# ScalarE's order changed in a conv and mixture-of-experts kernel: seeds of the inverse root and the negated maximum ahead of TensorE's turn, pooling matmuls one chunk later

### Which function is being tuned?

```python
x = x + conv(ln_c(x), w)           # x: (16, 128, 128, 128) f32
                                   # conv: gram = X X^T / N per image, y = gram X, out = w y
t = tokens(x)                      # (16, 16384, 128)
t = t + ffn(ln_t(t), gate_w, gate_b, weight1, weight2)

def ffn(x, ...):                   # E = 64 experts, H = 512, K = 8
    logits = x @ gate_w.T + gate_b
    probs = softmax(logits, axis=1)                 # over the tokens of an image
    topv, topi = top_k(probs per expert, 8)
    pooled = einsum('bked,bke->bed', x[topi], topv) # weighted sum of the 8 tokens
    out = gelu([pooled, 1] @ weight1) then [.., 1] @ weight2
    return zeros.at[topi].add(topv * out)           # scatter to the chosen tokens
```

### What does the change do?

ScalarE now begins a step that is not a border step with the normalisation of four tiles and with the seeds (`seed`), which stood behind two copies of TensorE's banks; the softmax comes before the normalisation of the next chunk's first half instead of behind it. The negated maximum, an input of the softmax, is made by ScalarE and no longer by GpSimd. The pooling matmuls of an image (`pool_rows`) and the copy of their result move from the step before a border step, behind the gram matmuls, into the border step, ahead of the second group of transposes; the gathers and what follows them are one step later too. The waits that keep the shared bank GM safe are moved with them.

```diff
--- before.py
+++ after.py
@@ -16,10 +16,10 @@
 RP = 20
 FIRST = -AHEAD
 PICK = 18
-FETCH = 32
-TAKEN = 40
-TURN = 47
-LATE_FETCH = {B - 3: NCH - NG, B - 2: NCH - 7}
+FETCH = 33
+TAKEN = 41
+TURN = 48
+LATE_FETCH = {B - 3: NCH - NG + 1, B - 2: NCH - 7}
 LATE_TAKEN = {B - 3: NCH - 11, B - 2: NCH - 2, B - 1: NCH + 11}
 LATE_TURN = {B - 3: NCH - 8, B - 2: NCH + 1, B - 1: NCH + 14}
 LAST = NCH + 14
@@ -372,11 +372,6 @@
                 settle(pool.tensor_scalar(wk[:, 3, 8:w], wk[:, 1, 8:w], 4.0 / C, 4.0e-5, ALU.mult, ALU.add))
                 pool.tensor_tensor(vv[:, s, 0:w], sq, part, ALU.add).then_inc(v_ready, 1)
 
-            def negate_max(a):
-                pool.wait_ge(max_ready, a + 1)
-                pool.tensor_scalar(negm[:, a % 2:a % 2 + 1], cand[:, (a // NG) % 2, a % NG, 0:1], -1.0, 1.0,
-                                   ALU.mult, ALU.mult).then_inc(negm_ready, 1)
-
             def root(t):
 
                 w, s = chain_width(t), t % 3
@@ -430,8 +425,6 @@
                     root(t - 1)
                 if has_after(t - 1):
                     scale_x2(t - 1, 0)
-                if has_after(t - 3):
-                    negate_max(t - 3)
                 if has_after(t - 1):
                     scale_x2(t - 1, 1)
                 for b in range(B):
@@ -515,6 +508,9 @@
 
             def softmax_part(a):
 
+                act.wait_ge(max_ready, a + 1)
+                act.activation(negm[:, a % 2:a % 2 + 1], cand[:, (a // NG) % 2, a % NG, 0:1], ACT.Copy, scale=-1.0
+                               ).then_inc(negm_ready, 1)
                 act.wait_ge(negm_ready, a + 1)
                 act.wait_ge(index_ready, a + 1)
                 act.activation(LG[:, :], LG[:, :], ACT.Exp, bias=negm[:, a % 2:a % 2 + 1],
@@ -527,27 +523,33 @@
 
             for t in range(FIRST, LAST + 1):
                 u, a = t + AHEAD, t - 2
+                border = has_after(t) and t % NG == 0
+                if not border and NG <= t + GRAM < NCH:
+                    norm_z(t + GRAM, 1, (0, 1, 2, 3))
+                if not border and has_chain(t - 1):
+                    seed(t - 1)
                 if has_after(a):
                     copy_x2(a, 0)
-                if has_after(t) and t % NG == 0:
+                if border:
                     act.wait_ge(bt_done, t // NG + 1)
                     act.activation(BT[:, :], GM[:, 128:256], ACT.Copy).then_inc(bt_copied, 1)
                 if u < NCH:
                     copy_xT(u, 0)
-                if NG <= t + GRAM < NCH:
-                    norm_z(t + GRAM, 1, (0, 1))
-                if has_chain(t - 1):
+                if border and has_chain(t - 1):
                     seed(t - 1)
-                if NG <= t + GRAM < NCH:
-                    norm_z(t + GRAM, 1, (2, 3))
+                if border and NG <= t + GRAM < NCH:
+                    norm_z(t + GRAM, 1, (0, 1, 2, 3))
                 if has_after(a):
                     copy_x2(a, 1)
+                for b in range(B):
+                    if t == turned_at(b):
+                        copy_pooled(b)
                 if u < NCH:
                     copy_xT(u, 1)
+                if has_after(t - 3):
+                    softmax_part(t - 3)
                 if 0 <= t + GRAM + 1 < NCH:
                     norm_z(t + GRAM + 1, 0, (0, 1, 2, 3))
-                if has_after(t - 3):
-                    softmax_part(t - 3)
                 b = at(t, PICK + 2)
                 if b is not None:
                     act.wait_ge(shift_ready, b + 1)
@@ -556,13 +558,8 @@
                                    bias=nb[:, 0:1]).then_inc(em_ready, 1)
                 if t >= -1 and (t + 1) % NG == 0 and (t + 1) // NG < B:
                     act.wait_ge(gram_done, t + GRAM + 1)
-                    if at(t, TURN) is not None:
-                        act.wait_ge(pool_rows_done, at(t, TURN) + 1)
                     act.activation(gram[:, :], GM[:, 0:128], ACT.Copy, scale=1.0 / N, accum_out=grow[:, 0:1]
                                    ).then_inc(gram_copied, 1)
-                for b in range(B):
-                    if t == turned_at(b):
-                        copy_pooled(b)
 
             act.preload_act_table_set("gelu_and_others")
             for s in range(RY):
@@ -903,6 +900,7 @@
                     pe.wait_ge(z_ready[0], v + 1)
                 if v % NG == 0 and h == 0 and v:
                     pe.wait_ge(bt_copied, v // NG)
+                    pe.wait_ge(pooled_ready, pos0(v // NG - 3))
                 for i in range(4 * h, 4 * h + 4):
                     z = zT[:, v % 2, i, :]
                     ins = pe.matmul(GM[:, 0:128], z, z, start=(v % NG == 0 and i == 0), stop=(v % NG == NG - 1 and i == 7))
@@ -927,7 +925,6 @@
 
             def matrix(i):
                 pe.wait_ge(gram_copied, i + 1)
-                pe.wait_ge(pooled_ready, pos0(i - 2))
                 pe.matmul(GM[:, 128:256], gram[:, :], convT[:, :], start=True, stop=False)
                 pe.matmul(GM[:, 128:256], grow[:, 0:1].to_broadcast([128, 128]), convN[:, :], start=False, stop=True
                           ).then_inc(bt_done, 1)
@@ -948,17 +945,17 @@
                     xT_tiles(u, 0)
                 if has_after(a):
                     x2_back(a, 1)
-                if u < NCH:
-                    xT_tiles(u, 1)
                 if has_after(t) and late:
                     conv(t, 0)
                     conv(t, 1)
+                for b in range(B):
+                    if t == turned_at(b):
+                        pool_rows(b)
+                if u < NCH:
+                    xT_tiles(u, 1)
                 if 0 <= v < NCH:
                     gram_tiles(v, 0)
                     gram_tiles(v, 1)
-                for b in range(B):
-                    if t == turned_at(b):
-                        pool_rows(b)
 
             pe.wait_ge(b_loaded, 48)
             pe.wait_ge(w1p_ready, 1)
```

### What does the profiler show before the change?

How to read it: one execution, slowest core, us unless ns; L and a number is a source line. 1 busy time by engine, 2 the same in 40 slices (tenths; PEclk the granted TensorE clock), 3 DMA queues, 4 the chain that set the end, 5 groups by cost and what they waited for, 6 DMA issues and landing times.

```text
span 2920.3 us, 57475 instructions
## 1 busy us (share of the span) xinstructions
PE 2208.6 (76%) x16934; PEld 1859.2 (64%) x16934; DVE 2227.4 (76%) x8402; ACT 1588.0 (54%) x4456; POOL 1796.1 (62%) x5628
## 2 busy tenths in 40 slices
PE   7989899989899898998989989866443445544445
PEld 6777777777777777777777777754233344544445
DVE  6889999999999999999999999976443445534432
ACT  6777777777777777777777777732211121211212
POOL 5666777777777777777777777787603443324410
PEclk9999999999999999999999999997776776767767
DMA  4444444444444444444444444343559999999999
GB/s 153 147 142 136 148 133 152 139 144 143 141 143 142 143 143 145 141 140 144 143 141 147 138 144 142 133 149 120 195 200 372 390 396 384 407 393 383 407 388 413
DMA packets 211529, 606.00 MB, mean 208 GB/s; under 512 B 20240, under 2 KB 22608, under 8 KB 178320
## 3 DMA queue, kind: packets, MB, share of 16 engines
q1 hardware_dynamic: 181520, 442.90, 43.0%
q10 hardware_dynamic: 17408, 134.22, 11.3%
q0 software_dynamic: 12288, 25.19, 2.6%
HBM read 324.31 MB, written 277.94 MB: 206 GB/s over the span
## 4 chain that ended last, share of the span: by engine, by line
POOL 24%; PE 22%; DMA 20%; ACT 19%; issue 10%; DVE 3%; SPq 2%; POOLq 0%; ACTq 0%; DVEq 0%
POOL z L398 12%; PE bank L916 9%; DMA Y<-row_scratch 8%; ACT bank L520 6%; PE bank L886 5%; DMA out_dram<-Y 5%; ACT zT L511 5%; ACT Y L489 5%; PE bank L878 2%; DMA tok_scratch<-G,RU_all 2%; POOL wk L387 2%; POOL pr L391 2%; ACT p L503 2%; POOL wk L386 2%; DMA tok_scratch<-zT,RU_all 2%
## 5 line engine op out<-in xcount | busy, mean ns | idle before, releaser
L398 POOL TENSOR_SCALAR z<-Y,pr 128x128 f32<-128x128 f32 x2048 | 733.3, 375 | 26.6 <-POOL pr L391 0.4
L511 ACT ACTIVATE zT<-Y,pr 128x128 f32<-128x128 f32 x1984 | 653.4, 393 | 13.5 <-POOL pr L391 13.3
L908 PE MATMUL bank<-zT 128*128 128x128 f32 x4096 | 560.8, 282 | 121.7 <-ACT zT L511 121.7
L638 DVE SCALAR_TENSOR_TENSOR Y<-bank,pr,Y 128x128 f32<-128x128 f32 x2048 | 571.0, 341 | 50.8 <-PE bank L878 40.3
L908 PEld LDWEIGHTS bank<-zT 128*128 128x128 f32 x4096 | 494.4, 192 | 168.4 <-ACT zT L511 168.4
L495 ACT ACTIVATE x2c<-bank 128x512 f32<-128x512 f32 x512 | 299.8, 586 | 482.6 <-PE bank L886 482.6
L1029 PE MATMUL bank<-ident,X 128*128 128x128 f32 x2048 | 297.6, 316 | 348.5 <-DVE Y L859 130.2
L1029 PEld LDWEIGHTS bank<-ident,X 128*128 128x128 f32 x2048 | 280.7, 166 | 365.4 <-DVE Y L859 133.4
L878 PE MATMUL bank<-BT,X 128*128 128x128 f32 x4096 | 505.5, 278 | 1.1 <-DVE Y L638 1.1
L878 PEld LDWEIGHTS bank<-BT,X 128*128 128x128 f32 x4096 | 484.4, 195 | 1.7 <-DVE Y L638 1.5
L597 ACT ACTIVATE Y<-bank 128x512 f32<-128x512 f32 x256 | 143.2, 599 | 608.7 <-PE bank L1029 390.9
(11 more groups left out here) (134 smaller groups left out, 2363.9 us busy)
## 6 DMA issues: line engine op xcount, KB each, us to landing
X<-in_x_dram SPq DMA_DIRECT2D x256, 512.0 KB, 4.1
tok_scratch<-Y SPq DMA_DIRECT2D x256, 512.0 KB, 3.2
X<-tok_scratch SPq DMA_DIRECT2D x64, 2048.0 KB, 17.9
out_dram<-Y ACTq DMA_DIRECT2D x64, 2048.0 KB
X<-in_L_ffn_weight_dram SPq DMA_DIRECT2D x24, 1024.0 KB, 11.6
Y<-in_L_ffn_weight_dram SPq DMA_DIRECT2D x8, 1024.0 KB, 11.5
Y<-row_scratch SPq DMA_DIRECT2D x32, 128.0 KB, 28.7
G<-tok_scratch,RU_all POOLq DMA_INDIRECT x176, 3.7
```

What stands on the lines that cost most here:

```text
L398: ins = pool.tensor_scalar(z2[:, (2 * a + h) % 3, i % 4, :], Y[:, a % RY, i, :], pr[:, a % RP, 8 + i:9 + i], 1.0, ALU.mult, ALU.mult)
L511: ins = act.activation(zT[:, w % 2, 4 * h + i, :], Y[:, w % RY, 4 * h + i, :], ACT.Copy, scale=pr[:, t % RP, 4 * h + i:4 * h + i + 1])
L638: ins = dve.scalar_tensor_tensor(tile, bank[h][:, (i % 4) * 128:(i % 4 + 1) * 128], pr[:, (a - 18) % RP, i:i + 1], tile, ALU.mult, ALU.add)
L908: ins = pe.matmul(GM[:, 0:128], z, z, start=(v % NG == 0 and i == 0), stop=(v % NG == NG - 1 and i == 7))
```

### How fast was the old version?

| | before |
|---|---|
| median of three runs, us | 2925.41 (2921.63 to 2929.51) |
| profiled execution, us; its span, us | 2922.07; 2920.3 |
| TensorE (PE) busy | 2208.6 us, 76% |
| VectorE (DVE) busy | 2227.4 us, 76% |
| ScalarE (ACT) busy | 1588.0 us, 54% |
| GpSimd (POOL) busy | 1796.1 us, 62% |
| granted clock of TensorE, share of full speed | 0.906 |

### What was expected?

VectorE and a ring through the other engines were taken to hold the pace. VectorE's waits, 0.29 us per step, bound the gain at 73 us over 256 steps; 60% of it, 45 us, gave 2880 us, range 2848 to 2914 us.

### Did it help?

The edit saved 2.3% of the run time.

| | before | after |
|---|---|---|
| median, us | 2926.15 (2921.63 to 2929.51) | 2857.2 (2855.02 to 2859.57) |
| ratio, 95% interval | | 0.9765 (0.9749 to 0.9782) |
| span of the profiled execution, us | 2920.3 | 2853.2 |

Behind a median stand the lowest and the highest run, behind the ratio its 95% interval. The kernel is 69 us faster. Where in time it gains is told by the copy of the conv matrix, which ScalarE makes once for each image. The first fence is that line in the kernel before, the second in the kernel after; the times are first and last start.

The account below looks back on a forecast made before the run.

Parts of the forecast that it names:

- What bounds the kernel: Pipeline steps of 7.69 us: VectorE, busy 473.08 of 500 us, and a ring through the other engines hold the pace.
- What opens it: ScalarE's list: seeds and four tiles of normalisation fall into its wait for TensorE's transposes, 1.83 us per step.
- the prediction's ring: GpSimd scaling and negation, ScalarE exponential, TensorE logits and transposes, ScalarE copies and seeds, GpSimd again; GpSimd waits 1.07 us per step.
- The negation: Softmax input: the 0.26 us per step wait for the negated maximum goes, and GpSimd loses that instruction.
- The pooling matmuls: Border step: 1.73 us of matmuls leave the path from last gram matmul to logits, for which VectorE waits 3.0 us.
- the wait for the next conv: Border step: the pooling matmuls come back later there, where VectorE may wait for the next conv; no size given.
- The size: Whole kernel: 45 us gained, 60% of what VectorE's waits allow, giving 2880 us.
- a bound of 73 us: VectorE's waits, 11.9 + 6.7 = 18.6 us in 65 steps, 0.29 us per step, taken over 256 steps.
- The share of 60%: Part of the 73 us counted on, 45 us; TensorE and GpSimd stay below VectorE per step, but not by much.
- The way to the other side: ScalarE waits for variances ahead of its copies, TensorE's banks free later; step grows 0.15 us, 2962 us; slower had chance 0.09.

### Why was the prediction right, and which of its steps were not?

The main cause of the 69 us is the new order of ScalarE's list: that order alone, with nothing else changed, took 2847.9 us against the 2927.6 of the kernel before run beside it, a gain of 80 us. It put work with early inputs into the time in which ScalarE had stood for TensorE's transposes, 118.7 us between 500 and 1000 us before and 1.3 us with that order. ScalarE making its own negation gives 16 us more on top of it (2832.0). The later pooling matmuls take 25 us back, to 2857.2 us.

**What bounds the kernel: right on the ring.** The prediction named two things that hold the pace: VectorE, and a ring through the exponential, logits, transposes, copies, seeds, GpSimd's root and scaling, and back by the negated maximum. The chain of the kernel before turns in that way, 7.54 us per ordinary turn; VectorE, which carried 3% of the chain that ended last, only followed. After, VectorE carries 57% of that chain.

**What opens it: right in kind, and the runs weigh the pieces.** Between 500 and 1000 us ScalarE stood 1.83 us per step for the transposes (118.7 us in 65 steps) and had its normalisations and seeds behind them in its list; in the kernel after it stands 6.7 us in that whole stretch. Moving only the four tiles of normalisation gave 56 us, moving only the seeds 36 us. They fill the same idle time and shorten the same turn, so they don't add up: putting the seeds back into their old place in the kernel after changed 2857.2 to 2862.2 us, within the noise. The seeds, at the centre of the prediction's ring, are the smaller half. What the softmax's earlier place gives was not tried alone; 80 us for the whole order less 56 for the normalisations leaves 24 us for it and the seeds together.

**The negation: right in kind, and its size was not in its wait.** The step was that ScalarE's wait of 0.26 us per step for GpSimd's negated maximum goes; that would be 67 us over 256 steps if all of it came back. With ScalarE making the negation and nothing else changed the kernel took 2902.0 us, a gain of 26 us, as ScalarE's own list needs 7.48 us for a turn where the ring through GpSimd took 7.54. Much of the gain lay in steps in which that ring was longer, up to 7.85 us: there GpSimd scaled four tiles in 1.72 us and not in 1.42, while VectorE ran two instructions of its own beside it.

**The pooling matmuls: wrong.** The step was that these 1.73 us of matmuls, moved one chunk later, leave the path to the border step's logits, for which VectorE waited 3.0 us per image. The prediction saw that VectorE "may wait for the next conv" in their new place, but gave that no price of its own and counted the move as a gain. The wait for the logits went without it: with the new order alone, the matmuls still in their old place, it was 0.6 us at most. In the new place they stand between two convs in the one step in which TensorE also makes the conv matrix, and VectorE waits 2.11 us there, once in most images. Putting them back, with the transposes and gathers that moved with them, made the kernel 25 us faster (2832.0 us). Moving work off a wait that another part of the change removes bought nothing and left a wait of its own.

**The size: 69 us where 45 were forecast.** The forecast was 60% of a bound of 73 us: VectorE's waits for logits and convs between 500 and 1000 us, 18.6 us or 0.29 us per step, taken for all 256 steps. In that stretch these waits were what could be won. They fell to 8.5 us, and to 1.0 us with the pooling back, while some 8 us of VectorE's idle time, in gaps too short for the list of waits, stayed (500 - 473.08 - 18.6 = 8.3 before, 500 - 483.46 - 8.5 = 8.0 after). The bound was too low for the start of the pipeline. A stretch of the first image (75 to 180 us), which has no chosen rows to work on yet, had 105 - 95.05 = 9.95 us of VectorE idle before and 1.2 after. The first two images gained 22 us, where the bound has 0.29 x 32 = 9; the thirteen behind them gained 3.3 us each, where the forecast had 45 / 16 = 2.8. Without the pooling move the kernel gains 96 us, more than the bound. The share of 60% was a guess. Of the reasons given for it the wait for the next conv did come, and the move cost 25 us; so the forecast came out as near as it did because a bound that was too low and a part that was a loss worked against each other, which is luck.

**The way to the other side: the wait came, the loss did not.** The prediction's rival was that ScalarE, standing for GpSimd's variances ahead of its copies, frees TensorE's banks later, and that a step grows by 0.15 us (38 us over 256 steps, so 2964 us by that sum and not the 2962 given). ScalarE does stand for the variances, 57.7 us in 59 steps between 500 and 1000 us, but it has the time, as it is busy for 384.80 us of 500, and VectorE is busy for 483.46. In the faster kernel with the pooling back the same wait was longer still, 82.0 us.

The Trainium skill, page "Perfetto Trace Analysis", section "Optimization Strategy", says to look for the gaps of the most-contended engine, to find the semaphore that it waits on, and to make what it depends on start sooner or end faster. The trace agrees: of VectorE's 18.6 us of waits between 500 and 1000 us 11.9 were for TensorE's logits, and the chain leads from these over the pooling and gram matmuls back to a normalisation in ScalarE's list, which was busy for 361.36 us of 500 only. The same section of the Trainium skill says that a gap that repeats on the engine that should be saturated can mean too little SBUF or PSUM for the next tile. Here VectorE's wait for the logits repeated once per image, and it fell from 3.0 to 0.6 us by order alone, with the same buffers.

### What carries over to other kernels?

Where every step of a pipeline takes the same time and no engine is full, follow one turn of the chain and look for the engine that is idle inside the turn and does work with early inputs behind that idle place; here moving such work into it was worth 80 us, and taking one link out of the ring 26. Judge the parts of a change one by one: two that open the same ring do not add up, and a part that looks good by the waits of the kernel before may be a loss once the ring is open. Before moving work to another step, ask which engine will need what is queued behind it there.

### What was not expected of the hardware?

The negation of a column of 128 values took 0.19 us on GpSimd and 0.20 us on ScalarE, and on ScalarE the exponential that needs it began 0.23 us after the negation began (1022.95 to 1023.18). A step that hands a value to the same engine cost no more here than the wait for another engine that it replaced, 0.26 us per step.

GpSimd's scaling of four tiles, 1.42 us in an ordinary step before, took 1.72 us in the step in which VectorE ran two instructions of 0.34 and 0.35 us beside it. That step was 0.31 us longer (7.85 us against 7.54). Whether the one slows the other was not tried by itself.
